# Fewer candidate sums, two low halves moved to VectorE, attention ahead of a transpose

## The edit

Both lists of eight are sorted, so the best eight sums are looked for among 36 in place of 64: all eight of the second list with the first of the first list, and the first four of the second list with each of the other seven. They lie one behind the other (8 + 7 x 4), and the ranks are worked out from the position by another formula. The low halves made in slots 8 and 10 move from TensorE and ScalarE to VectorE, and the two semaphores now count those made by each way. On TensorE, the transposes of the picks in slot 5 stand behind the slot's attention matmuls in place of ahead of them.

```diff
+    NSUM = K + (K - 1) * K // 2
+    LOW_LEFT = (0, 2, 4, 6, 12, 14)
-    C_SEARCH, C_PICK, C_HOT, C_FINAL = 64, 53, 16, 2
+    C_SEARCH, C_PICK, C_HOT, C_FINAL = 64, 56, 16, 2
...
+        def lows(n, left):
+            whole, rest = (n + LOW_LAG + 1) // NPAIR, (n + LOW_LAG + 1) % NPAIR
+            made = whole * len(LOW_LEFT) + sum(1 for k in LOW_LEFT if k < rest) - sum(1 for k in LOW_LEFT if k < LOW_LAG)
+            return made if left else n + 1 - made
...
-                    if lagged(stages, k, LOW_LAG) and n % 2 == 0:
+                    if lagged(stages, k, LOW_LAG) and k in LOW_LEFT:
                         low_part(n - LOW_LAG)
...
             def best_sums(b, pick):
...
+                every = sums.rearrange("p t h a -> p (t h) a")
+                pick.add(nc.vector.tensor_tensor(
+                    every[:, :, 0:K], side(0)[:, :, 0:1].to_broadcast([P, NT * NHEAD, K]), side(1), ALU.add))
+                pairs = [P, NT * NHEAD, K - 1, K // 2]
                 pick.link(nc.vector.tensor_tensor(
-                    sums.rearrange("p t h (a b) -> p (t h) a b", a=K), side(0).unsqueeze(3).to_broadcast(pairs),
-                    side(1).unsqueeze(2).to_broadcast(pairs), ALU.add))
+                    every[:, :, K:].rearrange("p g (a b) -> p g a b", b=K // 2),
+                    side(0)[:, :, 1:].unsqueeze(3).to_broadcast(pairs),
+                    side(1)[:, :, 0 : K // 2].unsqueeze(2).to_broadcast(pairs), ALU.add))
...
             def find_ranks(pick):
                 at = best_at.rearrange("p t h k -> p (t h k)")
-                pick.add(ts(rank[:, 0], at, 3, None, ALU.logical_shift_right))
-                pick.add(ts(rank[:, 1], at, K - 1, None, ALU.bitwise_and))
+                row, rows = quarter[:, 0], quarter[:, 1]
+                pick.link(ts(row, at, 2, None, ALU.logical_shift_right))
+                pick.add(ts(rank[:, 0], row, -1.0, 0.0, ALU.add, ALU.max))
+                pick.link(nc.vector.scalar_tensor_tensor(rows, row, 2.0, row, ALU.is_ge, ALU.mult))
+                pick.add(nc.vector.scalar_tensor_tensor(rank[:, 1], rows, -4.0, at, ALU.mult, ALU.add))
                 pick.met()
...
-                    if lagged(stages, k, LOW_LAG) and k % 2:
+                    if lagged(stages, k, LOW_LAG) and k not in LOW_LEFT:
                         low_part((it - 2) * NPAIR + k - LOW_LAG)
...
                     if "pick" in stages:
                         b = it - 1
-                        if k == TURN_AT:
...
-                            for q in range(4):
-                                t = turn(turned[:, q * P : (q + 1) * P], picks[:, q].rearrange("p t k -> p (t k)"),
-                                         ident16[:])
-                            t.then_inc(picks_turned, 1)
...
                         front(it, k)
                         if it == 0:
                             keys(k)
+                    if "pick" in stages and k == TURN_AT:
+                        if it == 1:
+                            pe.wait_ge(down_lo_ready, NE * ND // 4)
+                        turn_picks(it - 1)
```

More of the change, by code:

```diff
@@ L144, in cross_attention_and_expert_ffn @@
         work = hot_a[:, 0].rearrange("p c t -> p (c t)")
-        sums = work.bitcast(F32).rearrange("p (t h a) -> p t h a", t=NT, h=NHEAD)
+        sums = work.bitcast(F32)[:, 0 : NT * NHEAD * NSUM].rearrange("p (t h a) -> p t h a", t=NT, h=NHEAD)
         weight = work[:, 256:512].bitcast(F32)
@@ L153, in cross_attention_and_expert_ffn @@
         rank = numbers[:, 128:384].rearrange("p (s n) -> p s n", s=2)
+        quarter = hit[:, 0].bitcast(U16).rearrange("p (s n) -> p s n", s=2)
         key2_low, key2_high = rank[:, 0], rank[:, 1]
@@ L259, in cross_attention_and_expert_ffn @@
         low_made = sem("low_made")
-        w_lo_even = sem("w_lo_even")
-        w_lo_odd = sem("w_lo_odd")
+        w_lo_left = sem("w_lo_left")
+        w_lo_taken = sem("w_lo_taken")
         up_done = sem("up_done")
@@ L318, in lagged, with low_left @@
             return "dense" in stages if k >= lag else "tail" in stages
+        def low_left(n):
+            return (n + LOW_LAG) % NPAIR in LOW_LEFT
+        def lows(n, left):
+            whole, rest = (n + LOW_LAG + 1) // NPAIR, (n + LOW_LAG + 1) % NPAIR
+            made = whole * len(LOW_LEFT) + sum(1 for k in LOW_LEFT if k < rest) - sum(1 for k in LOW_LEFT if k < LOW_LAG)
+            return made if left else n + 1 - made
         def flat(t):
@@ L445, in low_part @@
             def low_part(n):
-                act.wait_ge(low_made, n // 2 + 1)
+                act.wait_ge(low_made, lows(n, True))
                 after(act, up_done, n + 1 - WBUF)
                 nc.scalar.activation(w_lo[:, n % WBUF].rearrange("p e t -> p (e t)"), h_ps[n % HBUF][:],
-                                     ACT.Copy).then_inc(w_lo_even, 1)
+                                     ACT.Copy).then_inc(w_lo_left, 1)
             def body(it, stages):
@@ L726, in best_sums @@
                 after(dve, s_filled, b * NG)
-                pairs = [P, NT * NHEAD, K, K]
                 side = lambda s: top[:, s].rearrange("p t h k -> p (t h) k")
+                every = sums.rearrange("p t h a -> p (t h) a")
+                pick.add(nc.vector.tensor_tensor(
+                    every[:, :, 0:K], side(0)[:, :, 0:1].to_broadcast([P, NT * NHEAD, K]), side(1), ALU.add))
+                pairs = [P, NT * NHEAD, K - 1, K // 2]
                 pick.link(nc.vector.tensor_tensor(
-                    sums.rearrange("p t h (a b) -> p (t h) a b", a=K), side(0).unsqueeze(3).to_broadcast(pairs),
-                    side(1).unsqueeze(2).to_broadcast(pairs), ALU.add))
+                    every[:, :, K:].rearrange("p g (a b) -> p g a b", b=K // 2),
+                    side(0)[:, :, 1:].unsqueeze(3).to_broadcast(pairs),
+                    side(1)[:, :, 0 : K // 2].unsqueeze(2).to_broadcast(pairs), ALU.add))
                 settle(dve)
@@ L841, in low_part @@
                                         w_hi[:, n % WBUF].rearrange("p e t -> p (e t)"),
-                                        ALU.subtract).then_inc(w_lo_odd, 1)
+                                        ALU.subtract).then_inc(w_lo_taken, 1)
             def body(it, stages):
@@ L1033, in low_part_done, with turn_picks @@
             def low_part_done(n):
-                pe.wait_ge(w_lo_odd if n % 2 else w_lo_even, n // 2 + 1)
+                pe.wait_ge(w_lo_left if low_left(n) else w_lo_taken, lows(n, low_left(n)))
+            def turn_picks(b):
+                pe.wait_ge(picks_ready, b + 1)
+                after(pe, s_stored, b * NG)
+                turned = s_ps[0][:].bitcast(F16)
+                for q in range(4):
+                    t = turn(turned[:, q * P : (q + 1) * P], picks[:, q].rearrange("p t k -> p (t k)"), ident16[:])
+                t.then_inc(picks_turned, 1)
             def product_with_up(it, k):
@@ L1108, in body @@
                             keys(k)
+                    if "pick" in stages and k == TURN_AT:
+                        if it == 1:
+                            pe.wait_ge(down_lo_ready, NE * ND // 4)
+                        turn_picks(it - 1)
+                    if "front" in stages:
                         if it == 1:
```

## The computation

```python
s1, i1 = jax.lax.top_k(sim1, K)      # K = 8 of 64, sorted, largest first
s2, i2 = jax.lax.top_k(sim2, K)
all_sc = (s1[..., :, None] + s2[..., None, :]).reshape(b, t, H, K * K)
fs, pk = jax.lax.top_k(all_sc, K)    # 8 of the 64 pairs
hidden = gelu(xn @ expert_down[fi]) * relu(fs)
out = hidden @ expert_up[fi]
```

## Baseline

| | before |
|---|---|
| median of three timed runs | 1153.95 us |
| the profiled execution, its own time | 1160.08 us |
| its span | 1158.3 us |
| TensorE busy (PE) | 1116.5 us, 96% |
| VectorE busy (DVE) | 1036.9 us, 90% |
| ScalarE busy (ACT) | 736.2 us, 64% |
| L1074 correction matmul 128x512 | 128 of 381 ns |
| L449 `w_lo` copy by ScalarE 128x512 | 128 of 589 ns |
| L840 `w_lo` subtraction by VectorE 128x512 | 128 of 683 ns |
| L743 index search over 64 sums | 256 of 224 ns, each behind a load of 78 ns |
| L590 ranks, 128x128 uint16 | 32 of 192 ns |
| L1088 transposes of the picks | 64 of 223 ns |

### Its profile

The page is one execution under the profiler, slowest core; times in us unless marked ns, Lnnn a source line. Parts: engine busy times, 40 slices in busy tenths (PEclk is TensorE's granted clock), DMA queues, the critical chain, the costliest instruction groups (busy, mean ns, idle before and its releaser), DMA issues.

```text
span 1158.3 us, 38461 instructions
## 1 busy us (share of the span) xinstructions
PE 1116.5 (96%) x15946; PEld 915.5 (79%) x15946; DVE 1036.9 (90%) x3977; ACT 736.2 (64%) x1273; POOL 22.2 (2%) x25
## 2 busy tenths in 40 slices
PE   6788899999999999999999999999999999998998
PEld 4665678878788888878788887878888887876887
DVE  3787999999999999999999999999999999998833
ACT  2277666666666676666676676576666666664654
POOL 7000000000000000000000000000000000000000
PEclk9599899999999999999999999999999999998999
DMA  9300000000000010101000000000000000000000
GB/s 332 126 2 20 11 11 3 29 3 29 3 20 12 3 29 3 29 3 29 3 20 12 2 29 3 29 2 23 9 20 12 2 20 3 10 3 10 3 11 10
DMA packets 18462, 26.96 MB, mean 23 GB/s; under 512 B 1008, under 2 KB 17264, under 8 KB 17264
## 3 DMA queue, kind: packets, MB, share of 16 engines
q1 hardware_dynamic: 18288, 24.51, 6.5%
HBM read 20.32 MB, written 4.19 MB: 21 GB/s over the span
## 4 chain that ended last, share of the span: by engine, by line
PE 84%; DVE 10%; ACT 2%; issue 2%; POOL 1%; DMA 1%; SPq 0%; DVEq 0%; ACTq 0%; POOLq 0%
PE bank L1068 27%; PE bank L1049 18%; PE bank L1051 9%; PE bank L1102 9%; PE bank L1193 7%; PE bank L1074 2%; PE bank L1177 2%; PE bank L1148 2%; PE bank L1165 2%; PE bank L1129 2%; DVE top_at L717 2%; PE bank L1155 2%; DVE hot_a L811 1%; PE bank L1021 1%; PE bank L989 1%
## 5 line engine op out<-in xcount | busy, mean ns | idle before, releaser
L1068 PE MATMUL bank<-z,down_t 128*128 128x256 f16 x3072 | 380.9, 274 | 1.4 <-DVE w_lo L840 0.9
L1049 PE MATMUL bank<-up,w_hi 128*128 128x256 f16 x2048 | 350.3, 273 | 6.5 <-DVEq L862 5.4
L1068 PEld LDWEIGHTS bank<-z,down_t 128*128 128x128 f16 x3072 | 296.5, 98 | 53.6 <-ACT w_lo L449 3.9
L458 ACT ACTIVATE bank<-bank,gelu_scale 128x512 f32<-128x512 f32 x256 | 169.5, 662 | 197.6 <-PE bank L1068 189.9
L1051 PE MATMUL bank<-up,w_lo 128*128 128x256 f16 x1024 | 279.7, 273 | 0.0
L1049 PEld LDWEIGHTS bank<-up,w_hi 128*128 128x128 f16 x2048 | 199.2, 98 | 48.8 <-issue 12.1
L495 ACT ACTIVATE s_all<-bank,s_scale 128x512 f32<-128x512 f32 x256 | 161.8, 684 | 84.8 <-PE bank L1102 84.8
L832 DVE TENSOR_TENSOR bank<-bank,s_all 128x512 f32<-128x512 f32 x256 | 177.7, 694 | 13.1 <-ACT bank L458 6.9
L442 ACT ACTIVATE w_hi<-bank 128x512 f16<-128x512 f32 x256 | 153.2, 598 | 50.2 <-DVE bank L832 50.0
L811 DVE TENSOR_TENSOR hot_a<-codes_t,col 128x2048 f16<-128x2048 f16 x128 | 155.5, 1214 | 3.0 <-PE bank L1102 2.5
L1102 PEld LDWEIGHTS bank<-hot_b,hot_a 64*128 64x128 f16 x8192 | 111.0, 93 | 32.8 <-issue 28.1
(11 more groups left out here) (134 smaller groups left out, 1098.8 us busy)
## 6 DMA issues: line engine op xcount, KB each, us to landing
x_in<-in_x SPq DMA_DIRECT2D x16, 256.0 KB, 2.8
q_t<-in_ctx SPq DMA_DIRECT2D x16, 256.0 KB, 3.0
s_all<-in_L_ffn_expert_down SPq DMA_DIRECT2D x4, 1024.0 KB, 10.7
s_all<-in_L_ffn_expert_up SPq DMA_DIRECT2D x4, 1024.0 KB, 13.8
out_dram<-x SPq DMA_DIRECT2D x16, 256.0 KB, 2.2
up<-in_L_ffn_w_q SPq DMA_DIRECT2D x1, 2048.0 KB, 12.6
up<-in_L_ffn_keys SPq DMA_DIRECT2D x2, 256.0 KB, 13.6
up<-in_L_xattn_w_q SPq DMA_DIRECT2D x1, 256.0 KB, 2.7
```

The source lines that it names most:

```text
L458: nc.scalar.activation(tile, tile, ACT.Gelu, scale=gelu_scale[:, 0:1]).then_inc(gelu_ready, 1)
L1049: mm(acc[t], w_hi[:, (n - UP_LAG) % WBUF, e, cols], up[:, 2 * j + e, part, :], start=(j == 0 and e == 0 and t == 0 and part == 0), stop=Fa ...
L1068: h = mm(h_ps[n % HBUF][:, e * NTOK : (e + 1) * NTOK], down_t[:, gp, a, j * P : (j + 1) * P], z16[:, (it + 1) % 3, zp, a, :], start=(e == ...
```

## Forecast, written ahead of the run

VectorE, no longer TensorE, was to set the period at 65.5 us a pass. Fourteen full passes at +0.03 us give +0.4, the first pass with picks and last two give back 1.5: about 1152.8 us, range 1146.5 to 1157.5.

## Measured

The edit hardly moved the run time (-0.21%).

The changed kernel takes 1150.81 us (median of 15 runs, 1150.26 to 1157.54) against 1154.10 us for the kernel before in 15 runs (1152.01 to 1155.82). The ratio is 0.9979, 95% interval 0.9970 to 0.9988: 0.2% faster, 3.3 us by the medians. The profiled execution took 1150.80 us, with a span of 1148.8.

What follows compares the result with a forecast made beforehand.

Steps and rivals of the forecast that it cites:

- VectorE becomes the limit of a steady pass: Steady pass: TensorE's time falls from 65.47 to 65.04 us; VectorE's free pass becomes 65.5 us and sets the period.
- The price of VectorE's work: VectorE per steady pass: two subtractions +1.2 us, 32 searches -0.93, sum in two pieces about -0.4, ranks +0.6; net +0.5.
- VectorE's room in a pass: Steady pass: real waits of 0.31 us for ScalarE's high half and about 0.15 for attention; VectorE could run roughly 65.0 us.
- The order of the transposes: Transposes behind the attention matmuls move the attention sum's operand 0.2 us forward, which keeps the wait ahead of it away.
- The passes at the ends: The first pass with picks and the last two, where VectorE has less to do, give back 1.5 us.

## Looking back

### Why the prediction was right, and which terms were wrong

The change gains 3.3 us because TensorE no longer stands on the picks with attention matmuls behind it in one pass, the first that has picks. That wait was 2.73 us, the clock fell behind it, VectorE in turn stood 3.23 us on the attention matmuls, and without all this the pass went from 57.54 to 54.52 us. With the order alone changed the kernel took 1150.65 us, and with the order put back in the changed kernel 1156.64, slower than without any change. The other two parts, taken together, bring nothing: with them alone the kernel took 1.5 us more than before. In the whole change, what is lost from the second to the fifteenth batch (+3.67 us, most of it in twelve steady passes) comes back in the pass after and at the end (-3.76). The smaller search seems to pay about 2 us: with it and the order, and the low halves left as they were, the kernel took 1148.72 us, against 1150.65 with the order alone on the same chip, though the intervals of the two just overlap. The two moved low halves then cost about 3 us.

**VectorE becomes the limit of a steady pass: right.** The forecast was that TensorE's 65.47 us would fall to 65.04 and that VectorE would take over. The chain that ended last was 84% TensorE before and is 71% VectorE after.

**The price of VectorE's work: right, term by term, to within 0.1 us.** Forecast was +1.2 for the subtractions, -0.93 for the searches, -0.4 for the sums, +0.6 for the ranks. The timeline of VectorE in slots 0 and 1, first of the kernel before, where the sums start at 590.06 and the maxima at 591.42, then of the changed kernel:

```profile
593.46 0.68 DVE L840 TENSOR_TENSOR w_lo<-bank,w_hi 128x512 f16<-128x512 f32 x1
...
594.65 0.09 DVE L743 MATCH_VALUE_LOAD hot_j<-best,hot_a 128x8 f32 x1
...
597.89 0.30 DVE L590 TENSOR_SCALAR hot_j<-hot_j 128x128 uint16<-128x128 uint16 x2
598.22 0.70 DVE L832 TENSOR_TENSOR bank<-bank,s_all 128x512 f32<-128x512 f32 x1
```

```profile
582.64 0.28 DVE L742 TENSOR_TENSOR hot_a<-top 128x128 f32<-128x128 f32 x1
582.84 0.62 DVE L745 TENSOR_TENSOR hot_a<-top 128x448 f32<-128x448 f32 x1
583.60 1.65 DVE L752 MAX8 best<-hot_a 128x8 f32<-128x36 f32 x16
585.17 0.67 DVE L860 TENSOR_TENSOR w_lo<-bank,w_hi 128x512 f16<-128x512 f32 x1
...
586.36 0.08 DVE L760 MATCH_VALUE_LOAD hot_j<-best,hot_a 128x8 f32 x1
...
589.12 0.20 DVE L603 TENSOR_SCALAR hot_a<-hot_j 128x128 uint16<-128x128 uint16 x1
589.35 0.20 DVE L603 TENSOR_SCALAR hot_j<-hot_a 128x128 uint16<-128x128 uint16 x1
589.46 0.28 DVE L769 SCALAR_TENSOR_TENSOR hot_a<-hot_a 128x128 uint16<-128x128 uint16 x1
589.78 0.29 DVE L770 SCALAR_TENSOR_TENSOR hot_j<-hot_a,hot_j 128x128 uint16<-128x128 uint16 x1
590.11 0.70 DVE L852 TENSOR_TENSOR bank<-bank,s_all 128x512 f32<-128x512 f32 x1
```

From start to start, the sums took 0.96 us (1.36 before), the sixteen maxima 1.57 (2.04), the sixteen index searches 2.76 (3.24) and the ranks 0.99 (0.33): -0.40, -0.47, -0.48 and +0.66, so -0.69 in all, and +0.51 with the two subtractions of 0.60. The two sizes from which the prediction took its 1.05 ns for a column (1.22 us for 1024 and 0.13 for 64) give 1.14 when worked out; measured were 1.05 for the maxima and 1.07 for the index searches, so the number was better than its derivation. A fixed part stays in every small operation: with 44% fewer columns, the maxima got only 23% shorter. The Trainium skill, "VectorE: DVE Perf Modes", section on the TRN2 errata, tells of such a fixed cost per instruction and gives (N + 151) / 0.96 ns for a float32 tensor-tensor of N elements. An estimate by that page is 291 and 624 ns for the two pieces of the sums; the trace agrees, with 0.28 and 0.62 us.

**VectorE's room in a pass: a step that failed.** The time that VectorE really waits for others was put at 0.46 us a pass, 0.31 ahead of a low half and 0.15 ahead of the attention sum, and so a steady pass at 65.5 us, +0.03. It measured 65.67, +0.21, and over twelve passes with two of irregular length +2.95 us. Two rows of the changed kernel, where VectorE waits for no other engine, show why:

```profile
534.06 0.29 DVE L820 TENSOR_TENSOR hot_a<-hot_a 128x128 f16<-128x128 f32 x1
534.56 0.69 DVE L860 TENSOR_TENSOR w_lo<-bank,w_hi 128x512 f16<-128x512 f32 x1 [0.21 <-DVE hot_a L820]
...
536.48 0.15 DVE L907 RECIPROCAL inv_sum<-row_sum 128x2 f32<-128x2 f32 x1
536.67 0.88 DVE L911 SCALAR_TENSOR_TENSOR x<-bank,inv_sum,x_in 128x256 f32<-128x256 f32 x2
```

Ahead of the low half, 0.21 us remain although ScalarE's half is there: that is VectorE's own gap behind the last operation of the picks, where by the program it waits for that operation and then signals the picks as ready. Of the 0.31 us before, only 0.10 were a wait. The 0.15 at the attention sum was real; it has gone. So the room was 0.25 us, and 65.46 - 0.25 + 0.51 = 65.72, near the 65.67 measured. The kernel with the low halves given back bears this out. There the idle time ahead of the low half is

```profile
539.51 0.69 DVE L860 TENSOR_TENSOR w_lo<-bank,w_hi 128x512 f16<-128x512 f32 x1 [1.13 <-ACT w_hi L455]
```

so the wait is 1.13 - 0.21 = 0.92 us, and with two subtractions more its pass of 65.41 us would be 65.41 - 0.92 + 1.20 = 65.69. With the low halves alone moved, the wait at the attention sum stays (0.34 us from the reciprocal to the sum, as with the order put back), and the sum is 65.46 - 0.10 + 1.20 = 66.56; 66.46 was measured, and that 0.10 us is not explained.

**The order of the transposes: right for the steady pass, missed where it mattered.** Transposes behind the attention matmuls were said to keep the wait ahead of the attention sum away. It does: with the order put back in the changed kernel, that wait returns and the pass takes 65.78 in place of 65.67. Its 3.0 us in the first pass with picks were in no term of the sum, though the trace of the kernel before had them as single waits of 2.73 us (TensorE) and 3.23 us (VectorE). This is the term that was put at nothing, and it is nearly the whole gain.

**The passes at the ends: the sum of 1.5 us had no working behind it, was too small and was put in the wrong place.** The first pass with picks was to have a share of it for the smaller search and gained nothing from that: 57.54 us with 64 sums and 57.55 with 36, order as before. The passes where VectorE has less to do gave 1.14 and 2.62 us. With the low halves alone moved they gave 0.42 and 1.97, with the searches and the order alone 1.81 at the end. Part of the 2.62 may go with the clock. Behind a stand of TensorE of about 4 us, which both kernels have there (3.92 and 4.11 us), the granted clock falls. Over 20 us from 10 us behind the sixteenth sums it was 0.83 before and 0.91 after:

```profile
1057.93:1077.93 20.00, 17.62 (x136) 14.35 (x137) 15.52 (x34) 8.21 (x16) 0.00 (x0) 0.83 0.05 15
```

```profile
1051.05:1071.05 20.00, 18.31 (x208) 15.45 (x209) 16.11 (x36) 8.83 (x16) 0.00 (x0) 0.91 0.05 15
```

With the order put back, where this stretch has no attention and hence the same work as in the changed kernel, the clock was 0.83 there as before, and the stretch gave back 1.65 us, 0.97 less. Each of these figures comes from one execution, so how the 2.62 us divide between the change and the clock stays open.

That the time landed in the range, 2.0 us under the forecast, was luck, since the misses went opposite ways: from the second to the fifteenth batch +0.4 us was forecast and +3.67 measured; for the first pass with picks and the two stretches at the end -1.5 was forecast and -6.78 measured, 3.02 of it by the order.

### What to carry to other kernels

When one engine sets the period, look at the passes that differ from the steady one for long single waits: a wait at the head of an in-order queue, with work behind it whose inputs are there, is worth a change of order even if it happens once, and it is worth what the engine that sets the pass loses by it. Moving work from the full engine to the next fullest pays only up to the waits that engine really has; count those against the gap that stays when it waits for nobody, not by its idle share and not by the idle time of the row. And test the parts of a change one by one: here the order had most of the gain, and leaving the moved low halves out made the kernel about 3 us faster.

### What the runs showed of the hardware

Standing costs TensorE more than the wait. In the first pass with picks of the kernel before, the six attention matmuls behind the 2.73 us wait took 2.88 us, where the same six took 1.56 in the changed kernel, behind a wait of 0.58. The windows view of that stretch, four us from the end of the wait in the kernel before, and four us in the changed kernel:

```profile
93.00:97.00 4.00, 3.92 (x12) 3.04 (x13) 0.75 (x3) 1.08 (x2) 0.00 (x0) 0.57 0.00 0
```

```profile
84.50:88.50 4.00, 3.38 (x14) 2.13 (x15) 3.54 (x16) 1.40 (x3) 0.00 (x0) 1.00 0.00 0
```

The granted clock was 0.57 of full speed on average in the one, so mostly the lower of its two levels (1.2 GHz in place of 2.4), and full in the other, though TensorE had stood there too, for 0.58 us twice. The Trainium skill, "TensorE: Matmul & The Clock Gate", section on what is actually happening, names these two levels and says that the array falls to the lower one when it has been idle; the trace agrees. About 1.3 of the 3.2 us that VectorE stood there came from the clock. For TensorE the estimate is 0.43 of 4 us, or 1.7 us of full clock lost. With the wait of 2.73 us, less the two of 0.58 that the changed kernel has, that makes 3.3 us, of which the pass got 3.0 back. When the clock fell is not what counts: with the low halves alone moved it fell later, the six matmuls took 2.31 us, TensorE's next ones ran at 0.50, and the pass was 57.50 us all the same.

A mean clock of 0.66 against 0.91 from 20 to 60 us went with a start that was 6.4 us longer, in code that is the same in both kernels, and with the low halves given back, again at 0.66, the start was as long as before (76.45 us). A profiled execution has to be cut into stretches before its span is set against another's.
